# First stage of a four-stage layer kernel: scan layout, transfers, normalisation and turning rearranged

## What was changed

All of it lies in stage a. The diff is cut to its core; declarations of semaphores and buffers are left out.

- The scan runs on 128 partitions (batch, head, half of the state's columns). The map of a head is stored for both halves, so the array of maps in DRAM has 96 values for each half where it had 64. The term lies as ninth column beside the eight products, put there by ACT, and the sum runs over nine.
- Maps come in by four ranges of chunks, states go out by five.
- POOL copies the maps of its own heads. The outputs are split 12 heads to 4.
- The first norm's application is shared: 20 rows on DVE, 12 on ACT. The last row of R is computed ahead of the others, and its transfer is issued then.
- The norm of the projection and the sum with x are one operation, y = v / s + x. ACT adds the row constant -m / s to it for the store; the last norm reads y without it.
- The last norm signals by groups of four rows. Two copies of 512 turn a group where eight of 128 did.

```diff
         def outputs_dve(dve, step):
-            step(dve.tensor_copy(s0, S0[:, 0:ND]))
+            step(dve.tensor_copy(s0, S0[:, 0:NDO]))          # NDO = 12, ND = 11
...
         def _(sp):
-            sp.wait_ge(r_ready, 2)
+            sp.wait_ge(row0_ready, 1)
+            sp.wait_ge(last_ready, 1)
...
-            for b in range(B):
-                sp.dma_start(ZS[b * H:(b + 1) * H].rearrange("p c a j k -> p c (a j k)"),
-                             z_dram[b].rearrange("c h x -> h c x")).then_inc(zs_in, 16)
-            sp.wait_ge(scanned, 1)
-            for b in range(B):
-                sp.dma_start(s_dram[b].rearrange("c h x -> h c x"),
-                             SI[b * H:(b + 1) * H].rearrange("p c k j -> p c (k j)")).then_inc(s_out, 16)
+            for (lo, hi), m_in in zip(MAPS, maps_in):     # (0, 4), (4, 11), (11, 20), (20, 31)
+                for b in range(B):
+                    sp.dma_start(ZS[b * 2 * H:(b + 1) * 2 * H, lo:hi],
+                                 z_dram[b, lo:hi].rearrange("c h (f x) -> (h f) c x", f=2)).then_inc(m_in, 16)
+            for k, (lo, hi) in enumerate(OUTS):           # (0, 8), (8, 16), (16, 24), (24, 29), (29, 32)
+                sp.wait_ge(scanned, k + 1)
+                for b in range(B):
+                    sp.dma_start(s_dram[b, lo:hi].rearrange("c h (f x) -> (h f) c x", f=2),
+                                 SI[b * 2 * H:(b + 1) * 2 * H, lo:hi].rearrange("p c j k -> p c (j k)")).then_inc(s_out, 16)
...
         def _(pe):
-            pe.wait_ge(xn1_ready, 1)
             for g in range(NG):
+                pe.wait_ge(xn1_ready, g + 1)
...
         def _(act):
+            act.wait_ge(rstd_ready, 1)
+            for q in range(ACT_ROW, L):                   # ACT_ROW = 20
+                ins = act.activation(xn[:, q, :], X[:, q, :], ACT.Identity, bias=nmr[:, q:q + 1], scale=nb.rstd[:, q:q + 1])
...
-                    act.copy(Zc[:, 0:ND, 0], z[:, :, DK:HZ].rearrange("p h m k -> p h k m"))
-                    act.copy(Zc[:, 0:ND, 1], z[:, :, 0:DK])
-                    act.copy(Zc[:, ND:H, 0], Zq[:, :, :, DK:HZ])
-                    act.copy(Zc[:, ND:H, 1], Zq[:, :, :, 0:DK].rearrange("p h k j -> p h j k")).then_inc(z_copied, 1)
+                    for f in range(2):
+                        act.copy(Zc[:, 0:ND, f, 0:DK * DK].rearrange("p h (k m) -> p h k m", m=DK),
+                                 z[:, :, DK:HZ].rearrange("p h m k -> p h k m"))
+                    act.copy(Zc[:, 0:ND, :, DK * DK:MZ],
+                             ZP[:, 0:2 * SD].rearrange("p (h a f x) -> p h a f x", h=ND, a=2, f=2)[:, :, 0]).then_inc(zp_copied, 1)
+            for (lo, hi), m_in in zip(MAPS, maps_in):
+                act.wait_ge(m_in, 16 * B)
+                lo = max(lo, 1)
+                while lo < hi:
...
+                    ins = act.copy(n9.rearrange("p (c x n) -> p c x n", c=e - lo, n=DK + 1)[:, :, :, DK], ZS[:, lo:e, DK * DK:MZ])
+                    lo = e
+                ins.then_inc(terms_ready, 1)
...
+            for g in range(NG):
+                act.wait_ge(y_ready, g + 1)
+                for q in range(4 * g, 4 * g + 4):
+                    ins = act.activation(V[:, q, :], X[:, q, :], ACT.Identity, bias=nmr[:, q:q + 1])
+            ins.then_inc(x1_ready, 1)
...
-                    for u in range(4):
-                        s = 4 * g + u + a
-                        ins = act.copy(XA[r, :, s:s + (NC - 1) * L + 1:L], x[r, u])
+                    xa = XA[r, :, a:a + T].rearrange("p b (c l) -> p l b c", l=L)
+                    ins = act.copy(xa[:, 4 * g:4 * g + 4], x[r])
...
         def _(dve):
-            dve.tensor_tensor(Rf[:, D:(L + 1) * D].rearrange("p (n k) -> p n k", k=DK), flat(xn).rearrange("p (n k) -> p n k", k=DK),
-                              rn[:, :].unsqueeze(2).broadcast_to([P, L * H, DK]), ALU.mult).then_inc(r_ready, 1)
+            for lo, hi in ((L - 1, L), (0, L - 1)):
+                n = (hi - lo) * H
+                dve.tensor_tensor(Rf[:, (lo + 1) * D:(hi + 1) * D].rearrange("p (n k) -> p n k", k=DK),
+                                  flat(xn)[:, lo * D:hi * D].rearrange("p (n k) -> p n k", k=DK),
+                                  rn[:, lo * H:hi * H].unsqueeze(2).broadcast_to([P, n, DK]), ALU.mult).then_inc(last_ready if hi == L else r_ready, 1)
...
             for c in range(1, NC - 1):
-                step(dve.tensor_tensor(stmp[:, :, :, :], ZS[:, c, 0].unsqueeze(1).broadcast_to([BH, DK, DK, DK]),
-                                       SI[:, c].unsqueeze(2).broadcast_to([BH, DK, DK, DK]), ALU.mult))
-                step(dve.tensor_reduce(SI[:, c + 1], stmp[:, :, :, :], AX.X, ALU.add))
-                step(dve.tensor_tensor(SI[:, c + 1], SI[:, c + 1], ZS[:, c, 1], ALU.add))
+                for r, (lo, hi) in enumerate(MAPS):
+                    if c == max(lo, 1):
+                        dve.wait_ge(maps_in[r], 16 * B)
+                        dve.wait_ge(terms_ready, r + 1)
+                t = terms(c)
+                m = ZS[:, c, 0:DK * DK].rearrange("p (m k) -> p m k", k=DK)
+                step(dve.tensor_tensor(t[:, :, :, 0:DK], m.unsqueeze(1).broadcast_to([P, DK // 2, DK, DK]),
+                                       SI[:, c].unsqueeze(2).broadcast_to([P, DK // 2, DK, DK]), ALU.mult))
+                step(dve.tensor_reduce(SI[:, c + 1], t, AX.X, ALU.add))
...
-            norm_apply(dve, step, nb, vs, vs)
-            step(dve.tensor_tensor(flat(X), flat(X), flat(V), ALU.add))
+            for g in range(NG):
+                for q in range(4 * g, 4 * g + 4):
+                    ins = dve.scalar_tensor_tensor(X[:, q, :], V[:, q, :], nb.rstd[:, q:q + 1], X[:, q, :], ALU.mult, ALU.add)
+                step(ins)
+                dve.sem_inc(y_ready, 1)
```

More of the change, by code:

```diff
@@ L60, in norm_stats, with norm_rstd @@
     step(ins)
+def norm_rstd(dve, step, nb):
+    for q in range(nb.n):
+        ins = dve.bn_aggr(nb.mv[:, q, :], nb.st[:, q, :])
+    step(ins)
+    step(dve.tensor_copy(nb.var[:, :], nb.mv[:, :, 1]))
+    rsqrt_on_dve(dve, step, nb.var[:, :], nb.rstd[:, :], nb.bits[:, :], nb.half[:, :], bias=LN_EPS)
 def norm_apply(dve, step, nb, src, dst, lo=0, n=None):
@@ L97, in stage_a @@
     BANK = 512
-    assert H == 16 and 2 * SD <= 3 * BANK and 3 * KD <= BANK
+    NDO = 12
+    NQO, KDO, SDO = H - NDO, NDO * DK, NDO * DK * DK
+    assert H == 16 and SDO <= 2 * BANK and 4 * KDO <= BANK and 2 * SD <= 3 * BANK and 3 * KD <= BANK
     with ExitStack() as ctx:
@@ L111, in stage_a @@
         PH = sb("PH", [P, L + 1, 2, D])
-        tmp = sb("tmp", [P, 2 * SD])
+        tmp = sb("tmp", [P, 2 * max(SD, SDO)])
         Zq = sb("Zq", [P, NQ, DK, HZ])
@@ L118, in stage_a @@
         Eq = sb("Eq", [P, NQ, HZ])
-        Zc = sb("Zc", [P, H, 2, DK, DK])
+        HS = DK * DK // 2
+        MZ = DK * DK + HS
+        Zc = sb("Zc", [P, H, 2, MZ])
         ss = sb("ss", [P, L * H])
@@ L123, in stage_a @@
         half = sb("half", [P, L * H])
-        late = sb("late", [P, NC * 2 * DK * DK])
+        late = sb("late", [P, NC * MZ])
+        assert L * NQ * HZ <= NC * MZ and 2 * B * H == P
         vq = late[:, 0:L * NQ * HZ].rearrange("p (l h c) -> p l h c", l=L, h=NQ)
-        ZS = late[0:B * H, :].rearrange("p (c a j k) -> p c a j k", c=NC, a=2, j=DK)
-        SI = sb("SI", [B * H, NC, DK, DK])
-        stmp = sb("stmp", [B * H, DK, DK, DK])
+        ZS = late[:, :].rearrange("p (c x) -> p c x", c=NC)
+        SI = sb("SI", [P, NC, DK // 2, DK])
         S0 = sb("S0", [P, H, DK, DK])
@@ L136, in stage_a @@
         nb = NormBuffers(sb, L)
+        nmr = sb("nmr", [P, L])
         PT = [pb("PT0"), pb("PT1")]
@@ L142, in stage_a, with terms @@
         WB = xn
-        x_in, w_in, prev_in, z_out, zs_in, s_out, s0_in, x1_out = (
-            sem("a_x_in"), sem("a_w_in"), sem("a_prev_in"), sem("a_z_out"), sem("a_zs_in"), sem("a_s_out"),
+        SUM9 = (DK // 2) * DK * (DK + 1)
+        PER = L * D // SUM9
+        assert 2 * PER + 2 >= NC - 2
+        def terms(c):
+            t, i = ((O, V, R)[(c - 1) // PER], (c - 1) % PER)
+            flat9 = t[:, :, :].rearrange("p l d -> p (l d)")[:, i * SUM9:(i + 1) * SUM9]
+            return flat9.rearrange("p (i m n) -> p i m n", i=DK // 2, m=DK)
+        MAPS = [(0, 4), (4, 11), (11, 20), (20, NC - 1)]
+        OUTS = [(0, 8), (8, 16), (16, 24), (24, 29), (29, NC)]
+        x_in, w_in, prev_in, z_out, s_out, s0_in, x1_out = (
+            sem("a_x_in"), sem("a_w_in"), sem("a_prev_in"), sem("a_z_out"), sem("a_s_out"),
             sem("a_s0_in"), sem("a_x1_out"))
@@ L148, in stage_a @@
         p_read, q_read, ph_dve, ph_pool = sem("a_p_read"), sem("a_q_read"), sem("a_ph_dve"), sem("a_ph_pool")
-        vq_ready, z_copied = sem("a_vq_ready"), sem("a_z_copied")
+        vq_ready = sem("a_vq_ready")
         normed, r_ready, w_turned, wT_ready, turned, xT_ready, projected, v_ready, gb_ready = (
@@ L152, in stage_a @@
```

(148 more changed lines are left out.)

## The computation

```python
x = x + _layernorm(_L0_attn_ref(_layernorm(x)))      # stage a: this one
x = x + _layernorm(_L0_ffn_ref(_layernorm(x)))       # stage b, 6 layers
x = x + _layernorm(_L1_attn_ref(_layernorm(x)))      # stage c
x = x + _layernorm(_L1_ffn_ref(_layernorm(x)))       # stage d
# _L0_attn_ref: rk = x / |x| per head, wk = rk one step back
def step(S, inp):                                    # S: 8x8 per batch and head
    pred = jnp.einsum('bhk,bhkd->bhd', wk_t, S)
    err = (v_t - pred) * b_t[..., None]
    S = S + wk_t[..., None] * err[..., None, :]
    return S, jnp.einsum('bhk,bhkd->bhd', rk_t, S) * g_t[..., None]
_, out = lax.scan(step, S0, xs);  return out.reshape(Bb, Tt, Dd) @ Wo.T
```

## Where the time went without the edit

| part of stage a | from, us | to, us | engine that is busy last |
|---|---|---|---|
| x arrives | 0 | 11.21 | transfer |
| first norm, of which its application 22.67 to 30.97 | 11.21 | 31.11 | DVE |
| squares, roots, R (R itself 47.95 to 52.3) | 31.11 | 52.3 | DVE |
| last rows of R to the next chunk; WB | 52.41 | 60.4 | transfer, DVE |
| recurrence, 32 steps | 60.4 | 286.3 | DVE |
| copies to Zc, and the store of the maps from 288.81 | 286.41 | 292.7 | ACT, transfer |
| maps come back | 292.7 | 304.8 | transfer |
| scan | 304.96 | 355.33 | DVE |
| states out and in again | 355.41 | 364.54 | transfer |
| outputs: DVE's 11 heads | 364.54 | 434.57 | DVE |
| outputs: POOL's 5 heads | 364.55 | 446.92 | POOL |
| norm of the projection, sum with x | 452.53 | 470.45 | DVE |
| last norm (its application 482.07 to 490.37) | 470.60 | 490.37 | DVE |
| turn into XA | 490.48 | 508.2 | ACT |

### Its profile

One profiled execution on the slowest core, in us unless ns is written; L12 is line 12 of the kernel. 1 busy time (PEld: TensorE's weight loads), 2 busy tenths in 40 slices (PEclk: granted clock), 3 DMA queues, 4 the chain that ended last, 5 costly groups with the idle time before them and its releaser, 6 DMA issues. The chain is left out here.

```text
span 4409.3 us, 106150 instructions
## 1 busy us (share of the span) xinstructions
PE 3807.3 (86%) x39573; PEld 2683.4 (61%) x39573; DVE 3625.8 (82%) x8009; ACT 2779.9 (63%) x5650; POOL 2893.4 (66%) x2909
## 2 busy tenths in 40 slices
PE   1002299999999999999999999999999999789998
PEld 1001167774777757776577756777577775567776
DVE  8988499997999889998899989999799986653334
ACT  1000278885888768886688857888588874543334
POOL 4955299983999749995799938999299970000000
PEclk7555599999999999999999999999999998989999
DMA  0010111120111101111111111111111110000000
GB/s 22 0 19 10 60 35 40 40 63 22 40 40 40 60 25 40 40 40 50 35 40 39 38 44 42 38 40 40 48 38 40 40 35 22 1 6 10 10 10 24
DMA packets 77813, 146.40 MB, mean 33 GB/s; under 512 B 24154, under 2 KB 49940, under 8 KB 75412
## 3 DMA queue, kind: packets, MB, share of 16 engines
q1 hardware_dynamic: 77332, 139.97, 10.9%
HBM read 33.44 MB, written 5.77 MB: 9 GB/s over the span
## 5 line engine op out<-in xcount | busy, mean ns | idle before, releaser
L696 POOL TENSOR_TENSOR b_qk<-b_qk,b_m 128x512 f32<-128x512 f32 x768 | 974.4, 1278 | 323.2 <-DVE b_m L1312 309.7
L703 POOL TENSOR_TENSOR b_qk<-b_qk,b_rn 128x512 f32<-128x512 f32 x768 | 776.6, 1042 | 83.3 <-DVE b_rn L1334 76.0
L789 PE MATMUL b_PQ<-b_wqkv,b_xst 128*128 128x512 f32 x1536 | 791.1, 598 | 38.2 <-POOL b_xst L691 23.7
L1309 DVE TENSOR_TENSOR b_qk<-b_PQ,b_tab 128x512 f32<-128x512 f32 x768 | 529.2, 689 | 113.8 <-ACT b_sq L1075 93.2
L1111 ACT COPY b_PTz<-b_PT 64x512 f32<-64x512 f32 x768 | 443.9, 578 | 239.9 <-PE b_PT L831 235.2
L1075 ACT ACTIVATE b_sq<-b_PQ 128x512 f32<-128x512 f32 x768 | 460.2, 599 | 169.9 <-DVE b_ss L1317 112.6
L807 PEld LDWEIGHTS b_PT<-identf,b_qk 128*128 128x128 f32 x3072 | 370.3, 141 | 318.8 <-issue 295.0
L1312 DVE TENSOR_TENSOR b_m<-b_PQ,b_tab 128x512 f32<-128x512 f32 x768 | 523.1, 681 | 0.0
L1317 DVE TENSOR_REDUCE b_ss<-b_sq 128x8 f32<-128x512 f32 x768 | 503.5, 676 | 0.0
L807 PE MATMUL b_PT<-identf,b_qk 128*128 128x128 f32 x3072 | 473.0, 277 | 3.8 <-ACT b_qTz L1083 2.2
L1083 ACT COPY b_qTz<-b_PT 64x512 f32<-64x512 f32 x768 | 441.1, 574 | 16.1 <-PE b_PT L807 11.4
(11 more groups left out here) (274 smaller groups left out, 7235.7 us busy)
## 6 DMA issues: line engine op xcount, KB each, us to landing
b_VS<-b_V SPq DMA_DIRECT2D x192, 384.0 KB, 3.5
b_VS<-b_V SPq DMA_DIRECT2D x192, 128.0 KB, 3.4
b_wqkv<-in_L_ffn_Wqkv_dram SPq DMA_DIRECT2D x6, 1536.0 KB, 8.1
b_tab<-in_rot_dram SPq DMA_DIRECT2D x6, 1024.0 KB, 8.4
d_w<-in_L_ffn_W_dram SPq DMA_DIRECT2D x32, 128.0 KB, 2.1
b_wo<-in_L_ffn_Wo_dram SPq DMA_DIRECT2D x6, 512.0 KB, 4.2
a_X<-in_L_attn_x_dram SPq DMA_DIRECT2D x1, 2048.0 KB, 8.2
x<-a_X SPq DMA_DIRECT2D x1, 2048.0 KB, 6.8
```

Source lines behind the costliest of these rows:

```text
L696: pool.tensor_tensor(x, x, m2[:, c % 2, :], ALU.add).then_inc(summed, 1)
L703: pool.tensor_tensor(x, x, rn[:, j % 2, 8 * c:8 * c + 8].unsqueeze(2).broadcast_to([P, 8, DH]), ALU.mult)\
L789: pe.matmul(PQ[c % 2][:, :], xst[:, j % 2, :], wqkv[:, c * 512:(c + 1) * 512], start=True, stop=True)\
L1309: dve.tensor_tensor(qk[:, j % 2, c * 512:(c + 1) * 512].rearrange("p (h d) -> p h d", d=DH), src, ctab, ALU.mult)
```

## Forecast, written ahead of the run

The prediction took stage a as one serial chain whose savings leave the total: 22.4 + 7.5 - 0.5 + 1 + 5.6 + 5.7 + 3.8 + 14 = 59.5 us, giving 4349 us, range 4338 to 4362.

## On the chip

Change in run time: -1.2%.

The changed kernel takes 4358.2 us (median of 4 runs, 4348.53 to 4361.18) against 4409.45 us before (4 runs beside them, 4408.68 to 4410.05). The ratio is 0.9881, with a 95% interval of 0.9867 to 0.9895: faster by 1.2%, about 51 us. The profiled execution took 4360.05 us, with a span of 4358.0 us and a granted clock of 0.935.

What follows compares the result with a forecast made beforehand.

Steps and rivals of the forecast that it cites:

- the turn: End of stage a: copies in groups end some 3.5 us behind the last norm instead of 17.8; 14 us saved.
- Stage a is one chain, and what follows only shifts: Whole kernel: what leaves stage a's serial chain leaves the total; the other 3900 us only shift.
- A scan step of 0.94 us in place of 1.68: Scan in stage a: smaller products and sums on DVE shorten each step; 30 steps save 22 us.
- Ranges: 7.5 us at the way in, 1 us at the way out: Around the scan: DVE waits only for the first range of maps; the last range of states saves about 1 us.
- The larger store of the maps: Before the scan: storing more map values takes back 0.5 us of the 7.5 saved on the wait for maps.
- The start, 5.6 us: Start of stage a: sharing the norm saves 2.9 us, the early last row hides a transfer; 5.6 us together.
- the split of the heads, 5.7 us: Outputs in stage a: DVE's 10.6 us idle behind POOL goes, a twelfth head costs DVE 4.9; 5.7 us saved.
- The sum with x, 3.8 us: After the projection: the separate 4.43 us sum goes, less 0.6 for group signals and a small operation; 3.8 saved.
- A lower clock later as the way to the other side: Later stages: a granted clock 1.6% lower would cost 62 us, ending at 4411 us; slower overall had chance 0.02.
- Half-size pieces that stall the scan, 10 to 15 us, as the other way back: Scan transfers: half-size descriptors could take back some 10 to 15 us, not all; no separate chance given.

## Looking back

### Why the prediction held, and where a term was wrong

The change makes the kernel about 51 us faster (ratio 0.9881) because stage a is one serial chain and became 52.7 us shorter, 508.45 to 455.73 us. The largest part is the scan with its transfers: with that alone changed, stage b started 32.1 us earlier and the kernel took 4377.49 us against 4411.69. The time lies in the forecast range, near its upper end, because stage a gave 6.8 us less than the 59.5 forecast for it. That is the miss of one term, the turn. Of the other terms some gave 2.9 us less and some 3.0 us more than forecast; that these cancelled was luck.

- *Stage a is one chain, and what follows only shifts.* Right. The scan part alone brought 32.1 us, as the sum of its rows said, the other changes the remaining 20.6 us, and stages b to d took 3900.9 us before, 3902.3 us after and 3902.1 us with the scan part alone.
- *A scan step of 0.94 us in place of 1.68.* Right: 425 and 453 ns where 0.42 and 0.45 us were forecast from DVE's price per element between 64 and 512 elements; 21.5 us saved of 22.4. With the maps and states each in one range the scan took 28.35 us instead of 28.84, so 0.5 of the missing 0.9 us is what the ranges cost it.
- *Ranges: 7.5 us at the way in, 1 us at the way out.* Right in kind, 8.5 and 3.0 us measured. With one range each way, stage b started 10.6 us later than with the ranges. What was undersized is the way out: only the last 3 of 32 chunks' states remain to be sent when the scan ends. The larger store of the maps, forecast to take back 0.5 us, took 5.1 us instead of 3.9, so 1.2; shorter copies ahead of it gave back 0.3.
- *The start, 5.6 us, and the split of the heads, 5.7 us.* Measured 5.4 and 5.7.
- *The sum with x, 3.8 us.* Measured 2.4: the group signals and the small operation were forecast at 0.6 us, and with the fused operation they cost 2.0. The fused operation takes 1.14 us for four rows against 1.04 for the norm's application alone, and each of the eight groups adds 0.15 us for its signal.
- *The turn, 14 us saved, "with copies of about 0.55 us".* This is the step that failed: 7.2 us. The forecast took the price of a flat 512-element copy. The copies into XA, which lies in SBUF, write elements 32 apart, and there the price is per element: 16.55 us for 64 copies of 128 before, 16.64 us for 16 of 512 after, 2.0 ns an element both times. The 2.0 ns could be read from the trace before, although that trace alone does not say whether the time goes with the elements or with the copies. Merging the copies gained nothing: by the two timelines all of the 7.2 us comes from the signals by groups, which let ACT begin 2.3 us after the norm's application begins instead of 9.6. No run took the groups without the merging. With flat destinations, in a kernel that leaves out the order of columns, a copy took 580 ns and stage b started another 7.2 us earlier, which is the missing part of that term; with runs of four, same result of the turn, 645 ns and 6.45 us.
- *A lower clock later as the way to the other side.* It did not come. The starts of stage b in all six kernels lie between 448 and 508 us, and the length of what follows shows no trend with them. In all six traces the granted clock over stages b to d is 0.98 of full speed, close to the upper of its two levels (2.4 GHz).
- *Half-size pieces that stall the scan, 10 to 15 us, as the other way back.* They did not. The states went in pieces of 128 bytes instead of 256 and the maps of 384 instead of 512, but after its first product the trace shows no wait of DVE for a range of maps, and the ranges cost the scan 0.5 us. No run shows a stall of 10 to 15 us.

The Trainium skill, on its page "SBUF — State Buffer", section "Door 1: The DMA port swizzle (why `[64,N]` ≈ `[32,N]`)", says that SBUF has lines of 16 bytes and that an access which crosses to a new line pays a penalty. The traces agree: 1024 ns where each f32 element goes to another such line, 645 ns in runs of four, 580 ns flat. They show that the jump costs, not that lines of 16 bytes are the reason: no run tried runs of two or eight, and the runs of four start at all four places within such a line, since each batch takes 1025 columns of XA.

### What to carry to other kernels

Price a copy by where its elements go, not by how many instructions carry it: the copies into XA took 2.0 ns an element in pieces of 128 as of 512, and 1.1 ns with a flat destination, so merging them saved nothing and another order of the same elements did. On a serial stage, cut a transfer so that its consumer needs only the first piece, and a result so that only the last piece is left to send; measure each piece between fixed points of the timeline, where a gain of 7 us stands clear although the whole kernel's runs spread by more. Handing over by groups paid here although the follower was the slower one, since it started 7.2 us earlier.

### What the runs showed of the hardware

- ACT's price for a jump was nearly all on the side of the destination XA, which lies in SBUF, and not on that of the source in PSUM, where PE's results lie. Jumps of 32 elements in the destination made a 512-element copy 1024 ns; with the jumps moved to the PSUM source (128 elements apart) and the destination in runs of four it took 645 ns, against 580 without any.
- 1.5 MB of maps in pieces of 384 bytes to 128 partitions, issued as four transfers, were there 10.4 us after the first issue. In the kernel before 1 MB in pieces of 512 bytes to 64 partitions, also four transfers, took 11.9 us. More and smaller pieces were no slower here; whether the number of partitions is the reason was not tried.
- The same kernel's runs spread by up to 12.7 us, and the shorter ones had a higher granted clock: spans of 4346.5, 4354.3, 4358.0 and 4359.2 us at 0.938, 0.936, 0.935 and 0.934. In the traces stage a repeats within about 0.5 us where its code is the same, while stages b to d take 3891.3 us in the run with flat copies, whose whole span has a mean clock of 0.939, and 3899 to 3903.5 us in the others, at 0.932 to 0.935. What makes the clock differ between runs of one kernel is open.
- A mean clock over the span mixes stages. In every trace it is 0.55 in stage a, near the lower level (1.2 GHz), where PE was busy 51 of 456 us in the changed kernel, and 0.98 after it, where PE was busy 3759 of 3902 us. A shorter stage a therefore raises the mean by itself, and 0.935 after 0.932 is no sign of a faster clock.
